# Ten looped steps written out, the mask's column read in place, and y's banks written whole by TensorE

**Trace summary.** One profiled execution on the slowest core, in us unless ns is written; L12 is line 12 of the kernel. 1 busy time (PEld: TensorE's weight loads), 2 busy tenths in 40 slices (PEclk: granted clock), 3 DMA queues, 4 the chain that ended last, 5 costly groups with the idle time before them and its releaser, 6 DMA issues.

```text
span 2673.7 us, 36163 instructions
## 1 busy us (share of the span) xinstructions
PE 2429.7 (91%) x11168; PEld 2054.5 (77%) x11168; DVE 2122.7 (79%) x2360; ACT 1753.4 (66%) x4011; POOL 1786.1 (67%) x1044
## 2 busy tenths in 40 slices
PE   5588999999999999999999999996869999999997
PEld 5576877777787787877777787774649999989896
DVE  5898999999999999999999999998733444444442
ACT  4676888888888887888888778887543333333331
POOL 0798999999999999999999999998610100000100
PEclk8799999999999999999999899998879999999998
DMA  7114202022120211202022120211052333333420
GB/s 226 62 49 154 80 12 90 15 84 76 29 88 19 83 47 59 87 12 91 15 83 74 31 87 18 76 42 56 25 173 95 122 131 119 122 121 125 142 81 18
DMA packets 90922, 208.63 MB, mean 78 GB/s; under 512 B 7743, under 2 KB 16575, under 8 KB 90499
## 3 DMA queue, kind: packets, MB, share of 16 engines
q1 hardware_dynamic: 81506, 184.61, 21.3%
q0 software_dynamic: 5120, 14.21, 1.7%
q10 hardware_dynamic: 4096, 7.34, 0.9%
HBM read 176.69 MB, written 29.98 MB: 77 GB/s over the span
## 4 chain that ended last, share of the span: by engine, by line
PE 36%; POOL 31%; issue 16%; DVE 12%; DMA 3%; ACT 1%; POOLq 0%; DVEq 0%; SPq 0%; ACTq 0%
POOL arena L954 20%; PE work L1555 12%; PE ring L1555 11%; POOL arena L959 6%; PE y L1540 5%; DVE ring L1235 4%; PE work L1368 3%; DVE arena L1070 2%; DVE arena L1244 2%; PE work L1391 1%; PE work L1407 1%; POOL arena L965 1%; POOL arena L892 1%; POOL arena L890 1%; POOL arena L888 1%
## 5 line engine op out<-in xcount | busy, mean ns | idle before, releaser
L954 POOL TENSOR_TENSOR arena<-arena 128x896 f32<-128x896 f32 x512 | 1058.3, 2089 | 56.8 <-PE y L1540 41.4
L806 ACT ACTIVATE ring<-arena,small 128x224 f32<-128x224 f32 x2048 | 795.4, 436 | 190.0 <-DVE arena L1244 150.4
L1540 PE MATMUL y<-arena,cst_sb 128*128 128x224 f32 x3584 | 779.7, 370 | 113.9 <-POOL arena L965 67.4
L1235 DVE TENSOR_TENSOR_SCAN ring<-ring,arena 128x896 f32<-128x896 f32 x400 | 809.4, 2024 | 57.9 <-POOL arena L954 39.6
L1540 PEld LDWEIGHTS y<-arena,cst_sb 128*128 128x128 f32 x3584 | 696.9, 199 | 192.0 <-POOL arena L965 75.4
L978 POOL DMA_INDIRECT out<-res,ids x32 | 44.7, 1395 | 642.0 <-DVE mst L1292 559.5
L1368 PE MATMUL work<-arena 128*128 128x224 f32 x1984 | 421.2, 370 | 19.8 <-DVE arena L1070 13.3
L1244 DVE TENSOR_TENSOR arena<-ring,arena 128x896 f32<-128x896 f32 x400 | 433.4, 1083 | 5.5
L1368 PEld LDWEIGHTS work<-arena 128*128 128x128 f32 x1984 | 393.6, 201 | 33.2 <-DVE arena L1070 17.8
L1307 DVE SCALAR_TENSOR_TENSOR hidden_lo<-work,hidden_hi 128x448 fp32r<-128x448 f32 x128 | 80.0, 625 | 345.8 <-ACT hidden_hi L856 345.8
L856 ACT ACTIVATE hidden_hi<-work 128x448 fp32r<-128x448 f32 x128 | 69.7, 544 | 370.3 <-PE work L1555 370.3
(11 more groups left out here) (194 smaller groups left out, 3340.8 us busy)
## 6 DMA issues: line engine op xcount, KB each, us to landing
weights<-in_w SPq DMA_DIRECT2D x64, 1024.0 KB, 7.1
arena<-bc_rows SPq DMA_DIRECT2D x128, 448.0 KB, 4.4
arena<-in_ctx SPq DMA_DIRECT2D x16, 896.0 KB, 5.8
expert_rows<-x2e SPq DMA_DIRECT2D x1, 7224.0 KB, 31.8
xrow<-expert_rows SPq DMA_DIRECT2D x8, 903.0 KB, 12.0
arena<-in_xT SPq DMA_DIRECT2D x16, 448.0 KB, 6.3
arena<-in_x SPq DMA_DIRECT2D x16, 448.0 KB, 3.6
out<-arena ACTq DMA_DIRECT2D x32, 224.0 KB, 2.3
```

What stands on the lines that cost most here:

```text
L806: last = nc.scalar.activation(decays[s % 2][:, i * L:(i + 1) * L], delta[:, k, :], ACT.Exp, scale=a_neg[:, n:n + 1])
L954: nc.gpsimd.tensor_tensor(u[:, u_of[s]], dx[:, k:k + 1, :].to_broadcast([P, QN, L]), bc[:, 0, q * QN:(q + 1) * QN, :], ALU.mult).then_inc( ...
L1235: nc.vector.tensor_tensor_scan(states, h, u_flat[:, u_of[s], :], 0.0, ALU.mult, ALU.add).then_inc(scan_done, 1)
L1540: last = nc.tensor.matmul(o, ident, u[:, u_of[s], i, :], start=False, stop=(q == Q - 1 and i == QN - 1), skip_group_check=True)
```

**Starting point.**

| what | value |
|---|---|
| time, median of 3 runs (lowest to highest) | 2677.05 us (2675.32 to 2677.08) |
| the profiled execution's own time | 2675.47 us |
| its span in the trace | 2673.7 us |
| TensorE busy over the span | 2429.7 us (91%) |
| VectorE busy | 2122.7 us (79%) |
| GpSimd busy | 1786.1 us (67%) |
| ScalarE busy | 1753.4 us (66%) |
| share of the chain that ended last: TensorE, GpSimd, issue, VectorE | 36%, 31%, 16%, 12% |
| scans on VectorE (L1235), 128x896, mean of one | 2024 ns and 2015 ns |
| GpSimd products for u (L954), 128x896, mean of one | 2089 ns |
| matmuls into y (L1540), 224 columns, mean of one | 370 ns |

**Computes.**

```python
# selective scan, 1024 inner channels, 16 states
deltaA  = exp(delta[..., None] * A)
deltaBu = delta[..., None] * Bm[:, :, None, :] * xc[..., None]
h_t = deltaA_t * h_{t-1} + deltaBu_t
y   = einsum('bdn,bn->bd', h, Cm) + xc * Dp          # the skip term
out = x + einsum('bld,ed->ble', y * silu(z), out_proj_w)

# cross block: a patch's row is plugged in at the tokens that it reaches
bidx = cumsum(patch_lens, axis=1) - 1
boundary_mask = zeros((bsz, seqlen)).at[arange(bsz)[:, None], bidx].set(1)
plug = clip(cumsum(boundary_mask, axis=1) - 1, 0, plen - 1)
depool_out = depool[arange(bsz)[:, None], plug]
```

**Change tried.** Three things change. The loop of `run_steps` becomes written-out steps on every engine, so that steps 2 to 11 have constant addresses and constant semaphore values. `mask_b`, its copy on VectorE and its semaphore go; TensorE reads the column of `mask` itself. In step -1 TensorE writes the full width of both banks of `y` once, by a matmul with `start=True` of other data, and ScalarE's first two skip terms wait for those matmuls and not for the bank's last reader.

```diff
-        mask_b = sb("mask_b", [H, 2])
...
-                               dt2 dt3 ssq""")
+                               dt2 dt3 ssq plain""")
...
-            with eng.Fori(FULL0, LAST - 4, 2) as i:
-                body(i, 0)
-                body(i + 1, 1)
+            for s in range(FULL0, LAST - 3):
+                body(s, s % 2)
...
                 if isinstance(step, int) and step == 0 and j < 2:
-                    act.wait_ge(w_free[2 + j], len(jobs_of[-1][2 + j]))
+                    act.wait_ge(y_plain, j + 1)
...
-                def masks():
-
-                    yield "mask"
-                    if isinstance(b, int) and b == 1:
-                        dve.wait_ge(s_mask, MASKS)
-                    nc.vector.tensor_copy(mask_b[:], mask[:, :, bass.ds(e, 1)].rearrange("p c o -> p (c o)")).then_inc(mask_taken, 1)
...
-                pe.wait_ge(mask_taken, e + 1)
+                if e == 0:
+                    pe.wait_ge(s_mask, MASKS)
                 for c in range(2):
-                    last = nc.tensor.matmul(bank[0:H, 0:L], mask_b[:, c:c + 1].to_broadcast([H, H]), upto[0:H, c, :],
+                    last = nc.tensor.matmul(bank[0:H, 0:L], mask[:, c, e:e + 1].to_broadcast([H, H]), upto[0:H, c, :],
...
+                def plain():
+
+                    yield "plain"
+                    for j in range(2):
+                        pe.wait_ge(w_free[2 + j], len(jobs_of[-1][2 + j]))
+                        apart(pe)
+                        nc.tensor.matmul(yb[j][:, 0:2 * L], ident, w_in[:, 0, 0:2 * L], start=True, stop=True).then_inc(y_plain, 1)
```

More of the change, by code:

```diff
@@ L227, in build_decoder @@
             "softplus_step", "softplus_ready", "delta_step", "delta_done"))
-        decay_ready, u_ready, scan_done, p_ready, pooled_ready, sum_done, y_done, skip_ready, multiplied = map(sem, (
-            "decay_ready", "u_ready", "scan_done", "p_ready", "pooled_ready", "sum_done", "y_done", "skip_ready", "pooled_multiplied"))
+        decay_ready, u_ready, scan_done, p_ready, pooled_ready, sum_done, y_done, skip_ready, multiplied, y_plain = map(sem, (
+            "decay_ready", "u_ready", "scan_done", "p_ready", "pooled_ready", "sum_done", "y_done", "skip_ready", "pooled_multiplied",
+            "y_written_whole"))
         x_res_loaded, ctx_loaded, ctx_step, ctx_ready = map(sem, ("x_res_loaded", "ctx_loaded", "ctx_step", "ctx_ready"))
-        mask_taken, g_exp = map(sem, ("mask_taken", "depool_exp"))
+        g_exp = sem("depool_exp")
         mv_step, n1_step, n2_step, normed, token_set, hx_ready, out0_ready, out0_stored = map(sem, (
@@ L268, in build_decoder @@
                   "t1": 24.01, "sp2": 25, "skip3": 26, "z3": 27, "square": 27.01, "sp3": 28, "logs": 30, "skip0": 31}
-        DVE_AT = {"mask": 0, "norm21.0": 1, "norm21.1": 1.01, "norm21.2": 2, "conv0.1": 3, "conv0.2": 3.01, "conv0.3": 3.02,
+        DVE_AT = {"norm21.0": 1, "norm21.1": 1.01, "norm21.2": 2, "conv0.1": 3, "conv0.2": 3.01, "conv0.3": 3.02,
                   "conv1.1": 4, "conv1.2": 4.01, "conv1.3": 4.02, "conv2.1": 4.03, "conv2.2": 4.04, "conv2.3": 4.05,
@@ L286, in build_decoder @@
         ACT_DRAIN = in_order("""norm2.0 drop0 tx0 norm2.1 drop1 sq0 sq1 depool tx1 hx0 t0 hx1 t1 exp""")
-        DVE_DRAIN = in_order("""norm21.0 mask gate3 norm21.1 norm21.2 res0.0 patches res0.1 res0.2 res1.0 res1.1 res1.2 best.0
+        DVE_DRAIN = in_order("""norm21.0 gate3 norm21.1 norm21.2 res0.0 patches res0.1 res0.2 res1.0 res1.1 res1.2 best.0
                                 best.1 best.2 best.3 best.4 chance.0 chance.1 slots.0 slots.1 slots.2 slots.3 norm20.0 norm20.1
@@ L1220, in side @@
                 return together(DVE_FIRST if first else DVE_DRAIN if not scan and not pre else DVE_AT, *(part() for part, there in (
-                    (masks, epi), (last_gate, epi), (gates, scan), (rows, tail), (convolutions, pro), (routing, tail), (residuals, epi),
+                    (last_gate, epi), (gates, scan), (rows, tail), (convolutions, pro), (routing, tail), (residuals, epi),
                     (corrections, pro), (patched, epi), (all_masks, first), (context_weights, isinstance(b, int) and b == 0)) if there))
@@ L1524, in side @@
                     (inputs, pro), (gate_inputs, pro), (steps, pro), (routing, tail), (outputs, epi), (patches, epi),
-                    (context, epi), (next_rows, pre)) if there))
+                    (context, epi), (next_rows, pre), (plain, isinstance(b, int) and b == -1)) if there))
             def body(b, par):
```

**Outcome.** Run time stayed within half a per cent, down by 0.49%.

The changed kernel takes 2658.39 us (median, 2657.3 to 2665.99) against 2675.32 us; the ratio is 0.9951 with a 95% interval from 0.9935 to 0.9966, so 9 to 17 us are gone. The changed kernel's times lie in two groups, near 2657.5 and at 2666 us, and the profiled execution is one of the second (span 2664.2 us).

A forecast was written before the change was run, and what follows sets the result against it. VectorE was taken to bound most of each step, GpSimd the turn to the next. About 31 us of VectorE relief, 60 to 65% passing, gave 2677 - 20 + 1 (new matmuls) = 2658 us, between 2645 and 2671.

The forecast's parts named there:

- two of GpSimd's waits: Looped steps: GpSimd waits ending with TensorE freeing a buffer (15.9 us) or a scan (8.7) can shrink, 2.5 us a step.
- eleven long ones of sixteen (22.5 us): VectorE's mask copies: about eleven long ones hold it 22.5 us, five short ones 1 us.
- 8 us of VectorE's time for four turns: Loop turns: first scan waits 3.08 us against some 1.0 ordinarily, costing VectorE about 2 us, four times.
- a wait for GpSimd: Where the loop turns, VectorE's first scan was said to wait 3.08 us for GpSimd.
- 60 to 65% of 31 us: VectorE is relieved of about 31 us by copies and turns; 60 to 65%, about 20 us, reaches the end.
- the 2677 from which the sum started: Starting time of the forecast sum, in us: 2677 - 20 + 1 = 2658.
- VectorE as the bound: Middle of the run: VectorE, busy 1105.41 of 1149.34 us, bounds most of the step; GpSimd bounds the turn to the next.
- The two matmuls that write y whole: New matmuls, once in the filling, 448 columns and 0.74 us each; counted as 1 us with their wait.
- The other way: Written-out code no better than the loop, GpSimd absorbing the copy, five pairs paying 2.2 us: 2688 us; slower overall 0.04.

**Why the prediction was right in its total and wrong in part of its sum.**

**Main cause.** The gain is the removal of a copy of two elements, from one SBUF tile to another, that VectorE made behind the first scan of each step. While GpSimd worked on a product it took 2.04 us. With the copy put back into the written-out kernel the time was 2675.97 us, that of the kernel before (ratio 1.0002, 0.9993 to 1.0012). With a reduction of the same two elements at the same place it was 2665.34 us written out (0.9967, 0.9952 to 0.9982) and 2661.67 us in the loop (0.9952, 0.9936 to 0.9969); the changed kernel has 2658.39 us (0.9951).

**Why the copy was long.** It isn't its work: the reduction takes 0.15 us in the middle of the same GpSimd products, and the copy itself takes 0.16 us where GpSimd has stopped. A long copy ends with a GpSimd product, within 0.03 us in all thirteen cases of the written-out kernel with the copy put back. A copy of eight elements that VectorE reads from PSUM takes 0.16 us while GpSimd works. The Trainium skill explains this on its page "SBUF — State Buffer", section "Who interferes with whom": VectorE and GpSimd share a pair of SBUF ports, which one instruction holds to its end; a copy can want the pair, and a reduction on trn2 never does. The trace agrees, with 2.04 us for the copy and 0.15 us for the reduction.

**How the copy reached the end.** The prediction let a share pass through two of GpSimd's waits, for a VectorE scan and for TensorE to free a buffer. The traces show the first as the road. A long copy pushes back the second scan of its step, and GpSimd's product with that scan's result waits for it: 0.82 us in step 3 of the written-out kernel with the copy, nothing with the reduction in its place. A second such wait, of some 0.75 us, comes 25.6 us into the step. From the first scan of step 2 to that of step 12 GpSimd waited 14.6 us for scans in the written-out kernel with the copy and not at all with the reduction; the stretch got 9.9 us shorter and GpSimd's idle time in it fell by 9.1 us. In the loop these waits were 8.7 us with the copy and 1.7 us with the reduction.

**The number of long copies was set too high.** The prediction counted eleven long ones of sixteen (22.5 us). The trace of the kernel before has nine, each some 1.9 us longer than its work, 17 us. All sixteen as a group:

```profile
L1162 DVE COPY mask_b<-mask x16: 156/2037/2073, 201.5 to 1930.6; 112x2 f32 x10, 112x2 f32<-112x2 f32 x6
```

The other seven took 0.16 to 0.25 us and found GpSimd at the end of a product or idle: four of them behind the turns of the loop, three in the first and the last steps.

**The turns of the loop were counted as gain, and weren't.** The prediction added 8 us of VectorE's time for four turns. VectorE does wait there: with the loop kept and the copy gone, the first scan of step 4 starts 3.13 us after the instruction before it, against 0.99 us written out. Nor is that, as the prediction read it, a wait for GpSimd: at all four turns of the kernel before GpSimd's first product of the step had ended 1.9 to 2.1 us before the scan began, where it ends 0.1 us before in a step without a turn. But that kernel took 2661.67 us, and the written-out one with the same reduction 2665.34 us, so writing out the steps shows no gain. In the kernel before, a step behind a turn took 112.0 us and the next 116.5 us, together 228.5 to 228.7 us, as two steps of the changed kernel (228.5 to 229.0 us) from step 4 to step 10. Behind a turn GpSimd waits 0.3 to 0.5 us for a scan, in three of the four such steps, and behind a long copy mostly twice, 1.4 to 1.8 us together; why VectorE's 2 us at a turn are made good was not settled beyond that. On the turn itself the Trainium skill, page "Runtime: NRT & Kernel Launch", section "Instruction fetch mechanics", says that a taken branch out of the fetched window stalls until the target is fetched. The trace agrees that there is a wait, 2.9 to 3.1 us at each turn where 1.0 us is there without one; that it is a fetch, no run shows. Taking the turns out gained nothing that could be measured.

**The share that reaches the end.** The prediction let 60 to 65% of 31 us pass, 20 us. Measured were 13 us by the ratio (9 to 17), 17 us by the medians, out of 17 us of copies. In the written-out kernel thirteen copies hold VectorE for 24 us, and taking them out gave 9.4 us (reduction) to 13.6 us (changed kernel) by the ratios. So that the total came near 2658 us was in part luck, as errors met: the turns (8 us) and two long copies (some 4 us) were relief that didn't exist, of the copies that did exist in the loop more passed, three quarters by the ratio, than the 60 to 65% that were assumed, and the kernel before is 2675.32 us by five runs and not the 2677 from which the sum started.

**VectorE as the bound.** The prediction put VectorE on most of the step. This holds for the copy's microseconds and no further. With VectorE's work cut by another 1.28 us a step the time was 2660.39 us, no gain. GpSimd with 2.13 us less a step gave 5.7 of 34 us by the medians and 8.6 by the ratios, TensorE with 2.15 us less a step 2.4 and 5.4 of 34. Of GpSimd's waits the prediction let those for a scan and for TensorE shrink and held those for DMA fixed. In the ten steps that the loop had, the waits for a VectorE scan vanished (8.7 us before), but those for TensorE to free a buffer grew from 15.9 to 27.3 us and those for DMA fell from 7.6 to 3.6. The growth goes with the written-out steps and hardly with the copy: with the copy gone and the loop kept it was 16.4 us, with the steps written out and the copy kept 23.2, with the reduction 27.4. Why TensorE frees the buffers later there was not settled; it can be what used up the time of the turns.

**The two matmuls that write y whole** were put at 1 us, from 0.74 us for each, and cost nothing to be seen. In the profile each is two, and together they took 2.51 us. They run from 80.97 us, while ScalarE still takes the logarithm and the exponential that the next sequence's rows need; ScalarE writes its first skip term at 83.27 us, 0.30 us after the start of that last exponential (82.97), as before (81.01 behind 80.72). The first scan comes later than before (87.67 us against 85.42), but that lateness is there in full at ScalarE's logarithm (81.22 us against 78.96), which waits for matmuls ahead of these. From the timeline of the changed kernel:

```profile
80.97 2.51 PE L1479 MATMUL y<-arena,cst_sb 128*128 128x448 f32 x4
...
82.97 0.39 ACT L600 ACTIVATE rinv<-rinv 128x224 f32<-128x224 f32 x1
...
83.27 0.80 ACT L651 ACTIVATE y<-arena,small 128x224 f32<-128x224 f32 x2
```

**The other way.** The prediction named, as the strongest way to a slower end, written-out code that runs no better than the loop while GpSimd absorbs the copy. Its first half came true, its second did not: the copy's time was on the path. Its price of 2688 us rests on 229.6 us for two looped steps; the looped stretch of 1149.34 us gives 229.9 and so some 2686 us.

**What to carry to other kernels.**

Look for VectorE instructions whose time has nothing to do with their size: two elements that take 2 us, and end with an instruction of GpSimd, wait for GpSimd. Read such data in place, or make the same move with an operation that doesn't wait there; a reduction over one element took 0.15 us where the copy took 2.04. Ask which engine next waits for the late result: the copy counted because GpSimd waited for the scan behind it. Don't add every idle stretch of a busy engine to a forecast: a wait of 3 us at each turn of the loop was plain in the trace, and taking it out gained nothing, which only a run with the loop kept and the copy gone could tell.

**What the hardware showed that was not expected.**

- The same two elements, from the same place to the same place, took VectorE 0.15 us as a reduction and 2.04 us as a copy while GpSimd worked.
- The changed kernel has times in two groups 8 us apart (near 2657.5 and at 2666 us); the mean granted clock of a whole execution was 0.954 to 0.955 in the first and 0.950 to 0.953 in the second. Which causes which was not tested.
- TensorE with four matmuls less in each step was granted a lower clock, 0.95 against 0.97 of full speed in the stretch from 322 to 1690 us, and over whole executions 0.940 and 0.945 against 0.950 to 0.955.
